# One fused block on one core: who normalises ahead of the transposes, and where the third group's products and transposes stand

## The edit

There are three parts.

1. All normalisations are VectorE's. In an attention step VectorE first does the uses that are no products (maxima, low parts, scaling), then normalises the tiles that the next slot transposes, then does the uses that are products (residuals, low parts of P). GpSimd keeps the addition of the bias, which now comes after the split of the attention output.
2. The rows of group 2 and group 3 are laid out anew: T1.0, F1.0 and two P change rows, each T2 comes one to three rows later or earlier, so that a row has at most three uses beside its block of maxima, and the loads of x come one row earlier or later.
3. ScalarE does the sums of a slot's last block for three heads, then the high parts of P or the copy of V, then the fourth head.

```diff
--- before.py
+++ after.py
@@ -86,31 +86,31 @@
     "N T3.4 O.6 | A | X3.7",
     "M F2.4 | A",
     "T3.5 O.7 | A",
-    "T3.6 F2.5 | A",
+    "T3.6 F2.5 | A | X1.0",
     "T3.7 F2.6 | A | LV",
     "F2.7 | A",
 )
 GROUP2_ROWS = (
-    "C P | A | X1.0",
-    "N P | A | X1.1",
-    "M P | A | X1.2",
-    "T1.0 P | A | X1.3",
-    "C T1.1 F1.0 | A | X1.4",
-    "T1.2 F1.1 | A | X1.5",
-    "N T2.0 T1.3 F1.2 | A | X1.6",
-    "M T2.1 T1.4 F1.3 | A | X1.7",
-    "T2.2 T1.5 F1.4 | A",
-    "T2.3 T1.6 F1.5 | A",
-    "T2.4 T1.7 F1.6 | A",
-    "T2.5 F1.7 | A",
+    "C P | A | X1.1",
+    "N T1.0 P | A | X1.2",
+    "M F1.0 | A | X1.3",
+    "P | A | X1.4",
+    "C T2.0 T1.1 P | A | X1.5",
+    "T1.2 F1.1 | A | X1.6",
+    "N T1.3 F1.2 | A | X1.7",
+    "M T2.1 T1.4 F1.3 | A",
+    "T1.5 F1.4 | A",
+    "T2.2 T1.6 F1.5 | A",
+    "T1.7 F1.6 | A",
+    "T2.3 F1.7 | A",
 )
 GROUP3_ROWS = (
-    "C T2.6 P | A",
-    "N T2.7 P | A",
-    "M V.0 | A",
+    "C T2.4 P | A",
+    "N T2.5 P | A",
+    "M T2.6 V.0 | A",
+    "T2.7 V.1 | A",
+    "C P | A",
     "P | A",
-    "C P | A",
-    "V.1 | A",
     "N V.2 | A",
     "M V.3 | A",
     "V.4 | A",
@@ -258,12 +258,12 @@
 HEAVY = [u for u in USES if u[0] in ("F1", "F2", "O")]
 HAT = {u: n for n, u in enumerate(HEAVY)}
 
-NORMALISED = [[u for n, s in enumerate(SLOTS) if n - (s.step is None) == k for u in s.uses() if u in TURN]
-              for k in range(len(SLOTS))]
-
-NORMAL_AT = {u: n + 1 for steps in (False, True)
-             for n, u in enumerate([u for k, s in enumerate(SLOTS) if (s.step is not None) == steps for u in NORMALISED[k]])}
-BY_POOL = {u for k, s in enumerate(SLOTS) if s.step is not None for u in NORMALISED[k]}
+NORMALISED = [[u for u in s.uses() if u in TURN] for s in SLOTS[1:]] + [[]]
+
+PRODUCTS = {u for u in USES if u[0] in ("P", "F1", "O", "F2", "V", "B")}
+for s in SLOTS:
+    small = [u not in PRODUCTS for u in s.uses()]
+    assert small == sorted(small, reverse=True)
 SETUP_USES = 5
 RING = 7
 
@@ -377,7 +377,7 @@
         mv_done = [sem(f"mv_done{n}") for n in range(3)]
         ve_done = [sem(f"ve_done{n}") for n in range(3)]
         rs_done = [sem(f"rs_done{n}") for n in range(3)]
-        hn_dve, hn_pool = sem("hn_dve"), sem("hn_pool")
+        hn_done = sem("hn_done")
         xb_done = [sem(f"xb_done{n}") for n in range(3)]
         mcol_done = sem("mcol_done")
         x_in = [sem(f"x_in{t}") for t in range(NX)]
@@ -430,9 +430,6 @@
 
         def stored(w):
             return x_out[XAT[w] % NX], 16 * (XAT[w] // NX + 1)
-
-        def normal_done(u):
-            return hn_pool if u in BY_POOL else hn_dve, NORMAL_AT[u]
 
         def taker(u):
 
@@ -660,21 +657,11 @@
                 nc.gpsimd.tensor_tensor(rstd[:, l, t:t + 1], ve[:, l, t:t + 1], small[:, 4:5], ALU.pow)\
                     .then_inc(rs_done[l], 1)
 
-            def normal(u):
-                kind, b, t = u
-                l = int(kind[1]) - 1
-                k = TURN[u]
-                if k >= 2:
-                    pool.wait_ge(ring_full, full(TRANSPOSED[k - 2]))
-                pool.wait_ge(rs_done[l], tile(b, t))
-                nc.gpsimd.tensor_scalar(hn[:, k % 2, :], x_tile(xw(kind, b, t)), mv[:, l, t, 0:1], rstd[:, l, t:t + 1],
-                                        ALU.subtract, ALU.mult).then_inc(hn_pool, 1)
-
             def add_bias(u):
                 kind, b, t = u
                 l = int(kind[1]) - 1
                 to = x_tile(xw(kind, b, t))
-                pool.wait_ge(*normal_done(u))
+                pool.wait_ge(hn_done, TURN[u] + 1)
                 if (l, b, t) == (1, 0, 0):
                     pool.wait_ge(ring_free, freed(("B", 0)))
                 nc.gpsimd.tensor_tensor(to, to, (bo2 if l == 1 else hb)[:, :], ALU.add).then_inc(xb_done[l], 1)
@@ -713,14 +700,11 @@
                         pool.wait_ge(s_exp, 4 * n + 4)
                         nc.gpsimd.affine_select(out=part, in_=part, compare_op=ALU.is_ge, fill=0.0, base=0,
                                                 pattern=[[0, 4], [1, P]], channel_multiplier=-1).then_inc(masked, 1)
-                for u in NORMALISED[k]:
-                    add_bias(u)
-                if after is not None and after.step is not None:
-                    for u in NORMALISED[k + 1]:
-                        normal(u)
                 for u in after.uses() if after is not None else []:
                     if u[0] == "O":
                         split_output(u)
+                for u in NORMALISED[k]:
+                    add_bias(u)
                 if s.step is None:
                     residual_rsqrt(s)
                 for n in s.weights:
@@ -782,7 +766,7 @@
                     dve.wait_ge(ring_full, full(TRANSPOSED[k - 2]))
                 dve.wait_ge(rs_done[l], tile(b, t))
                 nc.vector.tensor_scalar(hn[:, k % 2, :], x_tile(xw(kind, b, t)), mv[:, l, t, 0:1], rstd[:, l, t:t + 1],
-                                        ALU.subtract, ALU.mult).then_inc(hn_dve, 1)
+                                        ALU.subtract, ALU.mult).then_inc(hn_done, 1)
 
             def low(u, dst, src, hi, first=None):
                 dve.wait_ge(hi_done, split(u))
@@ -885,11 +869,18 @@
                 for u in s.uses():
                     if u[0] == "N":
                         inverse(u)
-                for u in NORMALISED[k]:
-                    if u not in BY_POOL:
+                if s.step is None:
+                    for u in NORMALISED[k]:
                         normal(u)
                 for u in s.uses():
-                    use(u)
+                    if u not in PRODUCTS:
+                        use(u)
+                if s.step is not None:
+                    for u in NORMALISED[k]:
+                        normal(u)
+                for u in s.uses():
+                    if u in PRODUCTS:
+                        use(u)
                 for u in s.uses():
                     if u[0] in ("F1", "O"):
                         dve.wait_ge(ring_free, freed(u))
@@ -950,18 +941,18 @@
                 act.wait_ge(value_done, step(b, g * STEPS + (STEPS if c else QPC)))
                 nc.scalar.activation(chunk(b, CHUNKS * g + c), accv[:, :], ACT.Identity).then_inc(accv_free, 1)
 
-            def block_sums(u):
+            def block_sums(u, heads):
 
                 _, b, g, qb, kc = u
                 c, r = qb // QPC, qb % QPC
                 n = CW if kc < c else P * (r + 1)
-                for h in range(4):
+                for h in heads:
                     at = 4 * h + r
                     act.wait_ge(a_max, block_at(u, h))
                     of = masked_scores[:, h, 0:n]
                     nc.scalar.activation(of, of, ACT.Exp, bias=mst[:, c + kc, at:at + 1], scale=-1.0,
                                          accum_out=ssum[:, c + kc, at:at + 1]).then_inc(a_free, 1)
-                if u == maxima(b, g, 1)[-1]:
+                if u == maxima(b, g, 1)[-1] and 3 in heads:
                     act.wait_ge(shift_done, group(b, g))
                     nc.scalar.activation(msh[:, :, :], msh[:, :, :], ACT.Exp, scale=-1.0).then_inc(shift_exp, 1)
 
@@ -1008,14 +999,15 @@
                 for u in (SLOTS[k + 1].uses() if k + 1 < len(SLOTS) else []):
                     if u[0] == "O":
                         high_output(u)
-                for u in s.uses():
-                    if u[0] == "A":
-                        block_sums(u)
+                for u in s.blocks:
+                    block_sums(u, range(4) if u != s.blocks[-1] else range(3))
                 for u in s.uses():
                     if u[0] == "P":
                         high(u)
                     elif u[0] == "V":
                         keep_values(u)
+                if s.blocks:
+                    block_sums(s.blocks[-1], (3,))
                 for n in s.weights:
                     high_weights(n)
 
@@ -1067,7 +1059,7 @@
                     m.then_inc(ring_full, 1)
                 elif kind in ("T1", "T2", "T3"):
                     t = u[2]
-                    pe.wait_ge(*normal_done(u))
+                    pe.wait_ge(hn_done, TURN[u] + 1)
                     for k in range(KC):
                         m = nc.tensor.transpose(psum(u)[:, P * k:P * k + P], hn[:, TURN[u] % 2, P * k:P * k + P], ident[:, :])
                     m.then_inc(ring_full, 1)
```

## The program it belongs to

```python
def _layernorm(x, axis=-1, eps=1e-05):
    m = jnp.mean(x, axis=axis, keepdims=True)
    v = jnp.var(x, axis=axis, keepdims=True)
    return (x - m) / jnp.sqrt(v + eps)
...
x = x + 0.5 * _L0_ffn_ref(_layernorm(x, axis=-1), L0_ffn_weight, L0_ffn_bias)
x = x + _L0_attn_ref(_layernorm(x, axis=-1), L0_attn_Wqkv, L0_attn_bqkv, L0_attn_Wo, L0_attn_bo)
x = x + 0.5 * _L0_ffn_ref(_layernorm(x, axis=-1), L0_ffn_weight, L0_ffn_bias)
```

```python
scores = jnp.einsum('bsnh,btnh->bnst', k, q) / math.sqrt(HEAD_SIZE)
scores = jnp.triu(scores) + -10000.0 * jnp.tril(ones, k=-1)
attn = jax.nn.softmax(scores, axis=2)
out = jnp.einsum('bnkq,bknh->bqnh', attn, v)
return out @ Wo + bo
```

## Where the time went without the edit

| what | value |
| --- | --- |
| median of 3 runs | 1261.48 us |
| lowest, highest run | 1250.35, 1263.49 us |
| the profiled execution, its own time | 1254.48 us |
| its span in the profile | 1252.8 us |
| TensorE matmul busy (PE) | 1142.1 us, 91% |
| ScalarE busy (ACT) | 946.8 us, 76% |
| VectorE busy (DVE) | 718.0 us, 57% |
| GpSimd busy (POOL) | 499.1 us, 40% |
| mean granted TensorE clock | 0.959 |

### Its profile

How to read it: one execution, slowest core, us unless ns; L and a number is a source line. 1 busy time by engine, 2 the same in 40 slices (tenths; PEclk the granted TensorE clock), 3 DMA queues, 4 the chain that set the end, 5 groups by cost and what they waited for, 6 DMA issues and landing times.

```text
span 1252.8 us, 26364 instructions
## 1 busy us (share of the span) xinstructions
PE 1142.1 (91%) x9466; PEld 720.7 (58%) x9466; DVE 718.0 (57%) x2228; ACT 946.8 (76%) x2699; POOL 499.1 (40%) x579
## 2 busy tenths in 40 slices
PE   4698999897899999997899999997999999998986
PEld 3465555454566666664566666664666666654454
DVE  6755435477635566677644665667643565654334
ACT  1248878886788888886788888887788888888641
POOL 4821120169601343559701343449801343500263
PEclk9888979899999999999899999999899999999799
DMA  7421211021111212321112211321111211100120
GB/s 251 143 93 52 103 52 36 19 70 52 36 36 68 71 35 70 120 70 44 44 36 69 69 36 56 108 95 44 43 37 59 80 36 53 44 10 3 36 68 34
DMA packets 41968, 77.71 MB, mean 62 GB/s; under 512 B 5488, under 2 KB 11632, under 8 KB 41840
## 3 DMA queue, kind: packets, MB, share of 16 engines
q1 hardware_dynamic: 41840, 76.04, 18.2%
HBM read 49.81 MB, written 25.17 MB: 60 GB/s over the span
## 4 chain that ended last, share of the span: by engine, by line
PE 66%; POOL 12%; ACT 11%; DVE 6%; issue 4%; DMA 1%; SPq 0%; ACTq 0%; POOLq 0%; DVEq 0%
PE bank L1055 26%; PE bank L1115 12%; PE bank L1145 9%; PE bank L1167 8%; ACT masked_scores L962 7%; PE bank L1080 6%; POOL hn L670 5%; POOL xt L680 3%; PE bank L1151 2%; PE bank L1072 2%; POOL rstd L660 2%; DVE masked_scores L816 1%; ACT prob L990 1%; DVE qT L792 1%; ACT qT L913 1%
## 5 line engine op out<-in xcount | busy, mean ns | idle before, releaser
L816 DVE CUSTOM_DVE_ANT_0 masked_scores<-bank,mask 128x512 f32<-128x512 f32 (+3 forms) x768 | 382.2, 554 | 287.9 <-PE bank L1115 250.0
L962 ACT ACTIVATE masked_scores<-masked_scores,mst 128x512 f32<-128x512 f32 (+3 forms) x768 | 462.9, 610 | 46.8 <-DVE mst L816 46.3
L990 ACT ACTIVATE prob<-bank 128x512 f32<-128x512 f32 (+3 forms) x768 | 312.8, 493 | 51.3 <-PE bank L1151 49.9
L714 POOL TENSOR_SCALAR_AFFINE_SELECT prob<-prob 128x512 f32<-128x512 f32 x128 | 81.5, 636 | 478.0 <-ACT prob L990 477.4
L1115 PE MATMUL bank<-kT,qT 32*128 32x512 f32 (+2 forms) x2304 | 198.1, 395 | 27.4 <-DVE qT L792 13.4
L1115 PEld LDWEIGHTS bank<-kT,qT 32*128 32x128 f32 x2304 | 112.3, 187 | 167.0 <-issue 83.3
L1055 PE MATMUL bank<-hT,wqk 128*128 128x512 f32 x768 | 198.2, 408 | 0.0
L1145 PE MATMUL bank<-qT,kT 32*128 32x512 f32 (+2 forms) x2304 | 185.0, 389 | 5.2 <-DVE mst L816 4.0
L1055 PEld LDWEIGHTS bank<-hT,wqk 128*128 128x128 f32 x768 | 143.7, 194 | 36.4 <-ACT prob L990 5.7
L670 POOL TENSOR_SCALAR hn<-xt,mv,rstd 128x512 f32<-128x512 f32 x76 | 157.8, 2079 | 0.7 <-POOL rstd L660 0.5
L1145 PEld LDWEIGHTS bank<-qT,kT 32*128 32x128 f32 x2304 | 104.8, 188 | 83.2 <-issue 59.8
(11 more groups left out here) (88 smaller groups left out, 1066.0 us busy)
## 6 DMA issues: line engine op xcount, KB each, us to landing
wqk<-weight_scratch SPq DMA_DIRECT2D x30, 512.0 KB, 3.3
wvo<-weight_scratch SPq DMA_DIRECT2D x20, 512.0 KB, 5.9
xt<-in_L_attn_x_dram SPq DMA_DIRECT2D x32, 256.0 KB, 3.6
residual_scratch<-xt SPq DMA_DIRECT2D x32, 256.0 KB, 2.0
xt<-residual_scratch SPq DMA_DIRECT2D x32, 256.0 KB, 2.7
out_dram<-xt SPq DMA_DIRECT2D x32, 256.0 KB, 2.0
o<-in_L_attn_Wqkv_dram SPq DMA_DIRECT2D x12, 256.0 KB, 4.4
weight_scratch<-o SPq DMA_DIRECT2D x6, 512.0 KB, 2.9
```

Source lines behind the costliest of these rows:

```text
L714: nc.gpsimd.affine_select(out=part, in_=part, compare_op=ALU.is_ge, fill=0.0, base=0, pattern=[[0, 4], [1, P]], channel_multiplier=-1).the ...
L816: nc.vector.tensor_tensor_reduce(masked_scores[:, h, 0:n], psum(u, h)[:, 0:n], mask[:, off:off + n], -SCALE, BIG, ALU.add, ALU.min, mst[:, ...
L962: nc.scalar.activation(of, of, ACT.Exp, bias=mst[:, c + kc, at:at + 1], scale=-1.0, accum_out=ssum[:, c + kc, at:at + 1]).then_inc(a_free, 1)
L990: nc.scalar.activation(prob[:, at % 2, h, off:CW], psum(("S", b, n), h)[:, off:CW], ACT.Exp, scale=SCALE)\
```

## Expected

The prediction took TensorE to set the pace except in three transitions bound by GpSimd's normalisations; 19 us of idle time and some 5 us of clock off 1261.5 us made about 1237 us, range 1221 to 1255 us (8 in 10).

## Timing with the edit

Change in run time: -3.6%.

The changed kernel took 1211.45 us, the median of 4 runs from 1209.96 to 1212.57 us; the kernel before, on the same chip, took 1256.28 us, the median of 4 runs from 1250.35 to 1263.49 us. The ratio is 0.964 with a 95% interval of 0.9575 to 0.9705, so the change takes 3.6% off. The profiled execution of after took 1212.57 us with a span of 1210.8 us and a mean granted clock of 0.952, against 0.959 before.

The account below looks back on a forecast made before the run.

Parts of the forecast that it names:

- the sum: Whole kernel: 19 us of TensorE's transition idle time and some 5 us of clock taken off 1261.5 us, about 1237 us.
- What bounds the kernel there: In the three batch transitions, waits run through GpSimd, mostly through pairs of normalisations, 2.079 us each against 0.546 on VectorE.
- The first term, 27 us of idle time in the transitions: TensorE loses 10.6, 9.1 and 7.3 us in the three transitions, agreeing with 29.5 us of waits for GpSimd's hn.
- The share that comes back, 70% or 19 us: In the transitions, 70% of 27 us returns, 19 us; VectorE near its limit holds up some banks.
- The clock, some 5 us: Some 5 us gained from a higher granted clock where TensorE pauses less.
- The strongest way to the other side, VectorE as the new limit everywhere: Wherever maxima free banks, VectorE limits; transitions return only 10 us, time about 1272 us; slower by over 1%: 0.07.
- The base: Time of the whole kernel before the change, from which the forecast started: 1261.5 us.

## Looking back

### Why the forecast missed on size

The main cause of the measured outcome is that GpSimd's in-order queue set the pace of TensorE while a batch's first transposes and feed-forward products run beside the attention of the batch before. Two stretches of each such transition are used here: the sixteen steps from the start of a batch's third group to the fourth step of its fourth, and in them the eight steps 4 to 11 of the third group. In the eight steps of the second transition GpSimd was busy for 55.2 of 59.3 us and TensorE for 48.7; in the other two GpSimd was busy for 54.6 or 54.7 of 58.4 us. Each way of relieving that queue shortened these steps and the kernel. With the normalisations alone given to VectorE the eight steps took 48.7 us and the kernel 1229.3 us; with the new rows alone, which spread the same GpSimd work over more steps, 51.0 us and 1231.0 us; with GpSimd adding the bias to 32 of 512 columns only (the rest left out) and all else as before, 48.2 us and 1230.3 us; with the whole change 47.1 us and 1211.5 us. The kernel before took 1256 to 1260 us beside them.

The step that failed is the size of the sum. It counted 19 us of TensorE's idle time and 5 us of clock; the two profiled executions differ by 41.9 us. The term that was most too small is the idle time of the transitions that comes back: 28.7 us in place of 19. Outside the transitions the sum had nothing; there idle time fell by 14.5 us, of which TensorE's own work, slower at a lower clock, took 11.1 us again.

- **What bounds the kernel there: right, but for one part.** The forecast put the loss in the three transitions and on GpSimd. 39.3 of the 41.9 us came from the sixteen steps of each transition. It saw pairs of normalisations as what fills the queue; cutting the additions of the bias alone took 11.1 us off the eight steps, so it was the whole of the queue and not the normalisations as such. A normalisation took 0.54 us on VectorE and 2.08 us on GpSimd. The Trainium skill ("GPSIMD Engine Reference", section 4.1, Engine selection) puts elementwise work on VectorE, and the trace agrees that it is faster there by these two numbers.
- **The first term, 27 us of idle time in the transitions: mis-sized.** It was summed over three stretches cut at round times, which left out parts of each transition (9.1, 10.6 and 7.3 us). Over the sixteen steps TensorE idled for 12.4, 12.2 and 10.7 us, 35.3 us in all. Of this, 28.1 us were waits for GpSimd's normalised tile, close to the 27 us; 4.8 us were waits for the low part of a query piece, which ScalarE's new order takes away, and 2.4 us the rest.
- **The share that comes back, 70% or 19 us: mis-sized.** All 28.1 us of waits for GpSimd's normalised tile went. Counting all waits, 28.7 of 35.3 us came back, 81%, and 6.6 us stayed. The reason given, that a VectorE near its limit would hold up banks, held only in part: in the eight steps VectorE was busy for 44.3 of 47.1 us, 94%, and TensorE idled for under 2 us. With the normalisations alone, on the old rows and in ScalarE's old order, VectorE stood at 98% in the eight steps of the second transition, 4.5, 4.5 and 4.3 us of idle time stayed in the transitions, and 62% came back. With ScalarE's new order added 8.9 us stayed in all, and with the new rows too 6.6 us. So the rows, once VectorE normalises, saved 2.3 us of idle time in the transitions. TensorE's busy time there was also 6.6 us less with them, at a higher clock; the kernel without them took 1216.8 us, 5 us more.
- **The clock, some 5 us: mis-sized.** For the same matmuls in the transitions TensorE's busy time fell from 282.4 to 271.7 us, 10.6 us, while the granted clock there rose from 0.95 to 0.97, 1.00 and 1.00. But ahead of the first transition its busy time rose by 5.7 us (clock 0.90 before, 0.86 after) and from the last batch's third group on by 5.4 us (0.92 and 0.85), so over the whole kernel the clock gave nothing back: the mean was 0.959 before and 0.952 after. Why it fell in these two parts is open. That the longer idle time in the transitions lowered the clock there agrees with where the low stretches stood before, but no run changed the one without the other, and without the new rows the clock was 0.96 to 0.98 with only 3.0 us of idle time in each transition.
- **ScalarE's order: left out of the sum.** The last head of a block now waits for the high parts of the projections. This took 0.7 us off the first four steps of most groups (22.90 to 22.19 us), 3.5 us off the steps between the transitions and, with this part alone, 4.1 us off the transitions themselves; alone it made the kernel 0.5% faster (ratio 0.9953, 0.9927 to 0.998). The wait it removes, of the maxima for the low part of the query piece, stood in the profile at 13.4 us and was 1.2 us with this part alone.
- **The strongest way to the other side, VectorE as the new limit everywhere: did not happen.** Outside the transitions the steps between took 533.4 us where they had taken 536.9, with all normalisations on VectorE. Moving them behind the residuals left the kernel at 1212.8 us, so their place in the slot is not part of the gain either.
- **The base.** The forecast of 1237 us started from 1261.5 us; the kernel before took 1256.3 us beside the changed one. In ratio it said 0.981 and the chip 0.964.

### What to carry to other kernels

When an engine with a low average (here 40%) stands above 90% in some stretch, take the whole of that stretch by its work, sum TensorE's idle time over it by what it waited for, and look at what the granted clock costs beside it; a clock that rises there can fall elsewhere, as it did here. An overfull in-order queue can be relieved by taking any of its instructions out of the stretch, to another engine or to another slot; such parts do not add up (29 us for the rows alone, 3 to 5 us beside the others). The receiving engine could be very full before it cost much: with VectorE busy for 94% of the eight steps TensorE idled for 1.9 us of them, with 96% for 2.8 us and with 98% for 2.9 us.

### What the runs showed of the hardware

A normalisation of 128x512 float32 with two values per partition took 2.079 us on GpSimd and 0.539 us on VectorE, 3.9 times less; an addition of two such tiles took 1.28 us on GpSimd, and one with an operand in PSUM 0.69 us on VectorE. The Trainium skill ("GPSIMD Engine Reference", section 4.1, Engine selection) calls operations with one input "roughly line-rate" on GpSimd and those with two inputs about twice as slow as VectorE's. The additions agree with that (1.9 times, though VectorE's had one operand in PSUM). The normalisation, whose inputs are one tile and two values per partition, does not: it takes longer on GpSimd than the addition, and the measurement decides.

The granted clock can be low while TensorE is busy nearly all the time. In the last batch of the kernel after, and of the kernel in which GpSimd adds only 32 of the 512 columns of the bias, the view by stretches shows (stretch, its length, busy time of PE, PEld, DVE, ACT and POOL, granted clock, DMA share, GB/s):

```profile
1097.31:1134.28 36.97, 34.09 (x271) 17.26 (x267) 15.26 (x55) 27.84 (x86) 5.08 (x8) 0.59 0.07 16
```

```profile
1089.01:1150.02 61.01, 56.62 (x418) 27.27 (x418) 25.10 (x94) 46.56 (x135) 5.10 (x8) 0.61 0.04 11
```

The second line is twelve attention steps. The same steps took the kernel before 54.44 us at a clock of 0.86:

```profile
1121.11:1175.55 54.44, 47.44 (x418) 23.64 (x418) 25.16 (x94) 46.16 (x136) 5.08 (x8) 0.86 0.04 11
```

A clock of 0.5 is 1.2 GHz and one of 1 is 2.4 GHz, so 0.59 is mostly the lower level, with TensorE busy for 92% of the stretch. The Trainium skill ("TensorE: Matmul & The Clock Gate", Part 1) makes the level a matter of how busy the array has been lately; the busy time of these rows alone does not tell the two cases apart. This stretch is worth up to 11 us to a kernel: from the last batch's third group to the end the one with the cut bias took 165.5 us, the kernel before 154.6 us. The mean clock also goes with the spread between runs of one kernel: four runs of the one with the cut bias took 1219 to 1233 us, at mean clocks of 0.967 to 0.947. What tips it was not found, so differences under 1% between kernels here should be read from stretches and not from single runs.
